# Half of the C products of a state-space recurrence moved into TensorE products with diagonal blocks

**Trace summary.** The page is one execution under the profiler, slowest core; times in us unless marked ns, Lnnn a source line. Parts: engine busy times, 40 slices in busy tenths (PEclk is TensorE's granted clock), DMA queues, the critical chain, the costliest instruction groups (busy, mean ns, idle before and its releaser), DMA issues.

```text
span 1475.4 us, 17941 instructions
## 1 busy us (share of the span) xinstructions
PE 1273.3 (86%) x6708; PEld 604.6 (41%) x6708; DVE 1008.8 (68%) x1295; ACT 526.2 (36%) x928; POOL 775.7 (53%) x834
## 2 busy tenths in 40 slices
PE   7899999988487877997478788999999999899978
PEld 3545444542132333342133333553545543444564
DVE  3477762556999999656999999273467762533992
ACT  2046554112644444105444443112046554122320
POOL 5344433410799999302999999143234433521233
PEclk9999999999598898996789899999799999999979
DMA  6670000301500000005100000303550000234301
GB/s 185 177 168 3 3 2 2 93 22 44 222 14 8 7 14 8 22 29 208 44 7 8 14 1 0 68 24 74 112 113 2 3 2 2 86 100 136 109 3 57
DMA packets 90901, 80.91 MB, mean 55 GB/s; under 512 B 29920, under 2 KB 78432, under 8 KB 88640
## 3 DMA queue, kind: packets, MB, share of 16 engines
q1 hardware_dynamic: 85824, 73.09, 17.8%
q10 hardware_dynamic: 3456, 6.29, 1.2%
q0 software_dynamic: 1536, 0.40, 0.1%
HBM read 62.79 MB, written 16.58 MB: 54 GB/s over the span
## 4 chain that ended last, share of the span: by engine, by line
PE 53%; POOL 28%; DVE 12%; issue 4%; ACT 3%; DMA 1%; SPq 0%; DVEq 0%; POOLq 0%; ACTq 0%
POOL arena L1083 12%; PE PS L1322 6%; POOL Wg L1083 6%; PE PS L399 5%; PE PS L323 5%; PE PS L355 5%; POOL arena L1055 4%; PE PS L386 4%; PE PS L935 4%; PE PS L914 3%; PE PS L767 3%; PE PS L633 3%; POOL Wg L1055 3%; PE PS L427 2%; DVE nmf L501 2%
## 5 line engine op out<-in xcount | busy, mean ns | idle before, releaser
L501 DVE TENSOR_REDUCE nmf<-PS 128x1 f32<-128x384 f32 (+3 forms) x352 | 203.7, 636 | 44.4 <-PE PS L357 44.3
L473 ACT ACTIVATE arena<-PS 128x1024 f32<-128x1024 f32 (+3 forms) x256 | 172.3, 707 | 146.3 <-PE PS L386 145.9
L965 PE MATMUL PS<-arena,ident 128*128 128x512 f32 x336 | 174.1, 655 | 49.1 <-POOL arena L1055 49.1
L1083 POOL TENSOR_TENSOR arena<-arena 128x1024 f32<-128x1024 f32 x84 | 195.8, 2354 | 2.2 <-DVE arena L1157 1.4
L591 POOL TENSOR_SCALAR_AFFINE_SELECT arena<-arena 128x256 f32<-128x256 f32 x256 | 103.0, 408 | 174.4 <-ACT arena L473 155.7
L1036 ACT ACTIVATE PS<-arena 128x511 f32<-128x511 f32 x256 | 165.7, 679 | 49.8 <-DVE arena L1168 29.7
L965 PE MATMUL PS<-Wg,ident 128*128 128x512 f32 x176 | 100.9, 715 | 74.3 <-DVE Wg L1172 37.6
L355 PE MATMUL PS<-arena 96*128 96x384 bf16 (+3 forms) x512 | 131.5, 307 | 10.2 <-DVE arena L492 4.8
L1168 DVE TENSOR_TENSOR_SCAN PS<-PS,arena 128x1024 f32<-128x1024 f32 x54 | 123.4, 2284 | 10.1 <-POOL arena L1083 9.3
L965 PEld LDWEIGHTS PS<-arena,ident 128*128 128x128 f32 x336 | 68.2, 209 | 148.2 <-issue 77.5
L914 PE MATMUL PS<-XT,arena 128*128 128x512 f32 x256 | 124.8, 603 | 0.0
(11 more groups left out here) (180 smaller groups left out, 2237.6 us busy)
## 6 DMA issues: line engine op xcount, KB each, us to landing
arena<-bc_dram SPq DMA_DIRECT2D x16, 1024.0 KB, 12.2
arena<-in_m_win SPq DMA_DIRECT2D x32, 256.0 KB, 2.7
split_q<-arena SPq DMA_DIRECT2D x48, 128.0 KB
arena<-split_q SPq DMA_DIRECT2D x16, 384.0 KB, 5.0
heads_qkv<-arena ACTq DMA_DIRECT2D x24, 256.0 KB, 2.6
arena<-heads_qkv SPq DMA_DIRECT2D x80, 64.0 KB, 2.8
arena<-split_q SPq DMA_DIRECT2D x16, 256.0 KB, 6.0
X<-in_x SPq DMA_DIRECT2D x4, 512.0 KB, 5.8
```

Of the source, the lines that this page charges most:

```text
L473: nc.scalar.activation(PT[:, v % 2, 2 * pair:2 * pair + 2, 0:w], PS[:, 2 + u % 2 * 2:4 + u % 2 * 2, 0:w], ACT.Exp, scale=SCALE).then_inc(m ...
L501: nc.vector.tensor_reduce(nmf[:, g % 2, qt, h:h + n], PS[:, ABANKS[a % NA], 0:n * (qt + 1) * P].rearrange("p (h n) -> p h n", h=n), AX.X, ...
L965: last = nc.tensor.matmul(PS[:, 4 + k % 2, :], ident[:, :], chunk_buffer(q)[:, e, :], start=False, stop=c == NCH - 1 and e == 1)
L1083: nc.gpsimd.tensor_tensor(chunk_buffer(q), dtu[:, k % 2, :].unsqueeze(1).broadcast_to([P, 2, SEQ]), Bbc[:, 2 * c:2 * c + 2, :], ALU.mult). ...
```

**Timings so far.**

| what | value |
| --- | --- |
| time, median of 3 runs | 1480.22 us (1477.73 to 1480.39) |
| the profiled execution's own time | 1477.21 us |
| its span | 1475.4 us |
| busy PE / DVE / ACT / POOL | 86% / 68% / 36% / 53% |
| chain that ended last, by engine | PE 53%, POOL 28%, DVE 12%, issue 4%, ACT 3% |
| POOL L1083 (u), all 128 of them | 300.4 us |
| POOL L591 affine select of 128x256 f32 (attention), mean | 408 ns |

**Task.**

```python
# L0_attn_b, 2 batches, 512 tokens, 1024 channels (8 tiles of 128), 16 states per channel
x, gate = split(hidden_states @ W_in.T)
x = silu(causal_conv(x))                       # 4 taps
ts, Bm, Cm = rms(split(x @ W_x.T))             # 32, 16, 16 columns
dt = softplus(ts @ W_dt.T + b_dt)
def step(state, inp):                          # state: 1024 x 16
    dA = exp(dt_t[..., None] * A)
    state = state * dA + (dt_t * u_t)[..., None] * B_t[:, None, :]
    y = einsum('bdn,bn->bd', state, C_t)
y = (y + x * D) * silu(gate)
return y @ W_out.T
```

**Change tried.** In chunks 0, 2, 4 and 6 nobody multiplies the state by C. TensorE turns the state of each of the chunk's two indices (four 128x128 transposes into bank 7), ScalarE copies it into SBUF, and TensorE then multiplies each turned 128x128 block, as the weights, by a 128x128 diagonal block of C, which puts the product back in the channel-by-token form and adds it into bank 4 or 5 (eight small matmuls for a chunk). GpSimd keeps the product of chunk 5 alone, VectorE those of 1, 3 and 7. Once per batch GpSimd turns the broadcast C of the four TensorE chunks into diagonal blocks by an affine select of 128x1024. The scan of a TensorE chunk writes to SBUF, so the first column of its decay banks keeps its zero. Gates are projected in chunks 4 to 7 into bank 6 alone, and their tanh moves into the next tile. The turned states lie in the buffers of two FFN operands, which are loaded again for the second FFN.

```diff
@@ -821,27 +822,56 @@
         ssT = at(8704, 512)[0:64, :]
         bc_dram = nc.dram_tensor("bc_dram", [BATCH, 2 * NSTATE, SEQ], F32, kind="Internal").ap()
         NCH = NSTATE // 2
-        POOL_C = (1, 4, 6)
+        PE_C, POOL_C, DVE_C = (0, 2, 4, 6), (5,), (1, 3, 7)
         C_BEHIND = 3
+        SCANS = NCH * DTILES
+        hT = [Wbt[:, :], bias_f[:, :]]
+
+        def among(chunks, q):
+
+            return q // NCH * len(chunks) + sum(c in chunks for c in range(q % NCH))
+
+        def on_pe(q):
+            return q % NCH in PE_C
 
         def on_pool(q):
             return q % NCH in POOL_C
 
-        def products_on_pool(q):
-
-            return q // NCH * len(POOL_C) + sum(c in POOL_C for c in range(q % NCH))
-
         def wait_product(eng, q):
 
             if on_pool(q):
-                eng.wait_ge(mm_["hc_p"], products_on_pool(q + 1))
+                eng.wait_ge(mm_["hc_p"], among(POOL_C, q + 1))
             else:
-                eng.wait_ge(mm_["hc_d"], q + 1 - products_on_pool(q + 1))
-
-        def wait_products(eng, q):
-
-            eng.wait_ge(mm_["hc_p"], products_on_pool(q))
-            eng.wait_ge(mm_["hc_d"], q - products_on_pool(q))
+                eng.wait_ge(mm_["hc_d"], among(DVE_C, q + 1))
+
+        def scan_steps(b):
+
+            lo, hi = SCANS * b, SCANS * (b + 1)
+            steps = []
+            for q in range(lo, hi + 2):
+                if q < hi and q % NCH == 0:
+                    steps.append(("skip", q // NCH, 0))
+                if q < hi and on_pe(q):
+                    steps.append(("turn", q, 0))
+                if lo < q <= hi and on_pe(q - 1):
+                    steps.append(("turn", q - 1, 1))
+                if lo <= q - 2 < hi:
+                    steps.append(("back" if on_pe(q - 2) else "sum", q - 2, 0))
+                if q < hi and q % NCH >= NCH - KC:
+                    steps.append(("gate", q, q % NCH - (NCH - KC)))
+            return steps
+
+        REL = [(kind, q, e) for b in range(BATCH) for kind, q, e in scan_steps(b) if kind in ("turn", "sum")]
+
+        def turned(q, e):
+            return REL.index(("turn", q, e)) + 1
+
+        def released(q):
+            return turned(q, 1) if on_pe(q) else REL.index(("sum", q, 0)) + 1
+
+        def state_done(eng, q):
+
+            eng.wait_ge(mm_["rel"], released(q))
 
         MRING = [("in", 0, i) for i in range(DTILES)]
         for b in range(BATCH):
...
@@ -901,8 +939,8 @@
 
             def free(R):
                 if R >= 2:
-                    pe.wait_ge(m["prj_free"], R - 1)
-                return PS[:, 6 + R % 2, :]
+                    pe.wait_ge(m["prj_free"], R if "gate" in (MRING[R][0], MRING[R - 1][0]) else R - 1)
+                return prj_bank(R)
 
             def project_step(kind, b, i, k):
                 R, n = slot(kind, b, i), WIN.index((kind, b, i))
...
@@ -952,21 +990,38 @@
                         pe.wait_ge(m["z_free"], b * DTILES + i - 3)
                     nc.tensor.matmul(PS[:, i % 4, :], Wdt[0:DT_RANK, i * P:i * P + P], ssT[0:DT_RANK, :],
                                      start=True, stop=True).then_inc(m["z_ps"], 1)
-                for i in range(DTILES):
-                    k = b * DTILES + i
-                    if k >= 2:
-                        pe.wait_ge(m["yg"], k - 1)
-                    pe.wait_ge(m["diag"], k + 1)
-                    nc.tensor.matmul(PS[:, 4 + k % 2, :], diag[:, k % 2, :], xs_[b][:, i, :], start=True, stop=False)
-                    for c in range(NCH):
-                        q = k * NCH + c
+                for kind, q, e in scan_steps(b):
+                    if kind == "skip":
+                        k = q
+                        if k >= 2:
+                            pe.wait_ge(m["yg"], k - 1)
+                        pe.wait_ge(m["diag"], k + 1)
+                        nc.tensor.matmul(PS[:, 4 + k % 2, :], diag[:, k % 2, :], xs_[b][:, k % DTILES, :], start=True, stop=False)
+                        continue
+                    k, c = q // NCH, q % NCH
+                    if kind == "gate":
+                        project_step("gate", b, k % DTILES, e)
+                    elif kind == "turn":
+                        pe.wait_ge(m["scn"], q + 1)
+                        pe.wait_ge(m["hct"], 2 * among(PE_C, q) + e)
+                        for tt in range(NTB):
+                            last = nc.tensor.transpose(PS[:, 7, tt * P:tt * P + P],
+                                                       chunk_buffer(q)[:, e, tt * P:tt * P + P], ident[:, :])
+                        last.then_inc(m["rel"], 1)
+                    elif kind == "back":
+                        pe.wait_ge(m["cdiag"], b * len(PE_C) + PE_C.index(c) + 1)
+                        pe.wait_ge(m["hct"], 2 * among(PE_C, q + 1))
+                        for n in range(2):
+                            for tt in range(NTB):
+                                last = nc.tensor.matmul(PS[:, 4 + k % 2, tt * P:tt * P + P], hT[n][:, tt * P:tt * P + P],
+                                                        Cbc[:, 2 * c + n, tt * P:tt * P + P], start=False, stop=False)
+                        last.then_inc(m["back"], 1)
+                    elif kind == "sum":
                         wait_product(pe, q)
-                        for e in range(2):
-                            last = nc.tensor.matmul(PS[:, 4 + k % 2, :], ident[:, :], chunk_buffer(q)[:, e, :],
-                                                    start=False, stop=c == NCH - 1 and e == 1)
-                        last.then_inc(m["y"], 1)
-                        if c < KC:
-                            project_step("gate", b, i, c)
+                        for n in range(2):
+                            last = nc.tensor.matmul(PS[:, 4 + k % 2, :], ident[:, :], chunk_buffer(q)[:, n, :],
+                                                    start=False, stop=c == NCH - 1 and n == 1)
+                        last.then_inc(m["rel"], 1)
                 pe.wait_ge(m["yg"], DTILES * (b + 1))
                 for t in range(NTB):
                     output(b, t)
...
@@ -986,9 +1041,21 @@
 
             def skip_term(k):
                 if k >= 2:
-                    act.wait_ge(m["y"], NCH * (k - 1))
+                    state_done(act, NCH * (k - 1) - 1)
                 i = k % DTILES
                 nc.scalar.activation(diag[:, k % 2, :], ident[:, :], ACT.Identity, scale=Dp[:, i:i + 1]).then_inc(m["diag"], 1)
+
+            def copy_turned(q, e):
+                act.wait_ge(m["rel"], turned(q, e))
+                act.wait_ge(m["back"], among(PE_C, q))
+                nc.scalar.copy(hT[e], PS[:, 7, :]).then_inc(m["hct"], 1)
+
+            def gate_tanh(b, i):
+                R = slot("gate", b, i)
+                act.wait_ge(m["prj_ps"], R + 1)
+                if b * DTILES + i:
+                    act.wait_ge(m["yg"], b * DTILES + i)
+                nc.scalar.activation(tz, prj_bank(R), ACT.Tanh, scale=0.5).then_inc(m["tz"], 1)
 
             act.wait_ge(m["par"], 8 * DMA)
             act.wait_ge(consts, CONSTS)
...
@@ -1026,24 +1093,28 @@
                     act.wait_ge(m["dt"], k + 1)
                     for c in range(NCH):
                         q = k * NCH + c
-                        if q >= 2 and on_pool(q - 2):
+                        if q >= 2 and (q - 2) % NCH not in DVE_C:
                             act.wait_ge(m["scn"], q - 1)
                         elif q >= 2:
                             wait_product(act, q - 2)
-                            if q % (NCH * DTILES) >= 2:
+                            if q % SCANS >= 2:
                                 nc.scalar.copy(PS[:, q % 2 * 2:q % 2 * 2 + 2, 0:1], h_zero.unsqueeze(2))
                         for e in range(2):
                             last = nc.scalar.activation(PS[:, q % 2 * 2 + e, 1:SEQ], dt_[:, i, 1:SEQ], ACT.Exp,
                                                         scale=Aneg[:, i, 2 * c + e:2 * c + e + 1])
                         last.then_inc(m["dA"], 1)
+                        for e in range(2):
+                            if q - 2 - e >= SCANS * b and on_pe(q - 2 - e):
+                                copy_turned(q - 2 - e, e)
                         if c == 4 and k + 1 < BATCH * DTILES:
                             skip_term(k + 1)
-                        if c == NCH - 1:
-                            R = slot("gate", b, i)
-                            act.wait_ge(m["prj_ps"], R + 1)
-                            if k:
-                                act.wait_ge(m["yg"], k)
-                            nc.scalar.activation(tz, PS[:, 6 + R % 2, :], ACT.Tanh, scale=0.5).then_inc(m["tz"], 1)
+                        if c == 2 and i:
+                            gate_tanh(b, i - 1)
+                for q in range(SCANS * (b + 1), SCANS * (b + 1) + 2):
+                    for e in range(2):
+                        if on_pe(q - 2 - e):
```

(43 more changed lines are left out.)

**After the run.** The edit hardly moved the run time (-0.48%).

The kernel after took 1472.25 us (median of 8 runs, 1467.58 to 1476.48), the kernel before 1479.82 us (8 runs, 1476.96 to 1481.83). The ratio is 0.9952 with a 95% interval of 0.9936 to 0.9968: faster by 0.5%, 7.6 us, where 36 us were forecast.

The account below looks back on a forecast made before the run. GpSimd bounded the recurrence before, VectorE would after: 8 x 23.3 = 186 us plus some 5 us makes a stage 191 us, not 211. Two batches save 40 us, less 4 us for stalls: 1444 us, range 1429 to 1466 us.

Parts of the forecast that it names:

- That GpSimd bounded the recurrence, and would fall from 27.1 to 22.4 us a tile: In the recurrence, GpSimd was the limit before; losing two products a tile takes it from 27.1 to 22.4 us.
- That VectorE would need 23.3 us a tile, and so set the pace: In the recurrence after the change, VectorE needs 23.3 us a tile and sets the pace, with little over GpSimd.
- That TensorE stays off the path: In each tile, TensorE gains 64 small operations, about 8 us, loses 8 large ones, and does not limit the recurrence.
- That 4 us in all cover the waits of decays behind copies: In ScalarE's queue, decays wait behind copies that wait for transposes; 4 us in all was allowed for such stalls.
- That filling and draining cost some 5 us a batch: At the ends of each batch's recurrence stage, filling and draining add some 5 us to 8 x 23.3 us.
- That the affine selects, about 6.5 us a batch, fall off the path: On GpSimd, four selects per batch cost perhaps 6.5 us, mostly while VectorE finishes dt or has u in hand.
- The way to a slower kernel: In the turned chunks, the one-bank round trip makes a tile 29 us, the kernel 1522 us; slower by over 0.2%: 0.07.

**Why the prediction was wrong.**

**Main cause.** The change was forecast at 1444 us and took 1472.25 us because ScalarE's copy of a turned state waits until TensorE has finished the eight small products of the chunk before, and the next decays stand behind that copy in ScalarE's queue. VectorE, which then sets the pace, waits 2.43 us in a tile (1.84 + 0.59), and a tile takes 25.49 us instead of about 23. With a second pair of buffers for the turned states, and all the work kept, the tile took 23.35 us and the kernel 1447.15 us: 25.1 of the 28 us that were missing (23.8 us if each is taken against the kernel before of its own series).

**That GpSimd bounded the recurrence, and would fall from 27.1 to 22.4 us a tile:** right. It was busy for 209.8 of 211 us before (a tile took 26.7 us), and for 22.2 us of a tile after.

**That VectorE would need 23.3 us a tile, and so set the pace:** right as a sum (22.8 us busy), wrong as the pace, which was 25.49 us. The most loaded engine sets the pace if the others can run ahead of it; here they could not, and with the second pair of buffers, where they could, the tile took 23.35 us.

**That TensorE stays off the path:** this is one of the two steps that failed, and its term was mis-sized too. The prediction priced 64 small operations at the 0.60 us of four transposes, 8 us in all; by that row alone they come to 16 x 0.60 = 9.6 us. Transposes cost about that (0.44 to 0.66 us for four), but the eight small products of a chunk, which multiply 32-bit data in two records each, take 1.79 us, so the 64 cost about 11.4 us (4 x 1.79 + 8 x 0.53). Against the eight 0.86 us products that went, TensorE gained 4.5 us of work a tile by that count (its busy time rose by less, from 20.9 to 22.9 us, with the granted clock at 0.87 before and 1.00 after), and it was busy for 22.9 of 25.5 us; the chain of waits ran on it for 15.8 us at a stretch. Still its load alone was not the limit: with 2.5 us a tile of gate projection left out, the kernel took 1462.18 us, only 10.1 us less, and TensorE had five waits of 0.82 to 0.99 us in a tile where it had three.

**That 4 us in all cover the waits of decays behind copies:** the other step that failed. That decays stand behind copies was foreseen, but the copies were thought to wait for transposes. The wait that counted was another one, for the small products that still read the buffers the copy writes over; and the term was off by nearly ten times: in the two recurrences VectorE waited for decays for 36.8 us in all, 30 times (two rows of its waits from 395 to 925 us, 34.4 and 2.4 us). The order was a part of it: with ScalarE making the decays ahead of one such copy (and of the gate's tanh) in each tile, the kernel took 1461.39 us, 10.9 us less. The Trainium skill says in "Perfetto Trace Analysis", section "Tensor Engine Instruction (MATMUL, LD_WEIGHTS)", that ScalarE, VectorE and GpSimd take their instructions strictly in order; the trace agrees: ScalarE idled for 3.52 us at the copy with decays behind it whose inputs were ready.

**That filling and draining cost some 5 us a batch:** too small. The drain alone, from VectorE's last product to the first output product, is 9.1 and 9.4 us, where it was 4.3 us. TensorE has two gate steps, a chunk of small products and the sums still to do there, and the tanh of the last gate comes behind the gate steps. With no turned chunks but gates and tanh moved as in the change it was 6.7 and 6.0 us, and the kernel took 1483.74 us, slower than before by 0.42%.

**That the affine selects, about 6.5 us a batch, fall off the path:** nearly. They took 1.54 us for the first of a batch and 1.09 us for each of the other three, 4.8 us a batch, and the waits of VectorE's scans put down to GpSimd were two, 2.8 us together (1.90 and 0.95 us, each in the second tile of a batch); whether the selects caused them was not tested.

**The way to a slower kernel,** 1522 us by a round trip through one bank that takes 7.3 us for a pair of chunks, was the right kind of loss at the wrong strength, 25.5 us a tile or 6.4 us a pair, and without the reuse of the buffers, which cost the most.

**What to carry to other kernels.**

When work is levelled over three engines until each is busy for about 22.5 us of a round, the sum of the busiest no longer tells the time: draw the round through the queues, with every buffer that one engine must give back before the next may write, and ask what stands behind a blocked instruction in its in-order queue. A copy that waits for the reader of its old contents wants a second buffer before it wants less work: here that was worth 25 us, against 10 us for a tenth less work on TensorE. Price a small product from a small product of the same type, not from a transpose of the same shape.

**What the runs showed of the hardware that was not expected.**

A 128x128 transpose of 32-bit data is one record, and four of them take 0.44 us where the small products follow at once; a 128x128 product of 32-bit data is two records, and eight products take 1.79 us, 0.22 us each, twice as long as a transpose.

The first chunks of a batch ran at the lower of TensorE's two clocks. TensorE idled for 16.3 us before them, the granted clock is 0.50 of the full 2.4 GHz (1.2 GHz) from 388 to 406 us and 1.00 from 408 us on, and the same eight records took 1.91 us at the lower and 1.06 us at the full clock, as its timeline after shows:

```profile
396.87 1.12 PE L1008 MATMUL PS<-ident,Wg 128*128 128x128 f32 x4 [16.28 <-DVE Wg L1242]
...
403.63 1.91 PE L1016 MATMUL PS<-arena,Wbt 128*128 128x128 f32 x8
...
410.69 1.06 PE L1016 MATMUL PS<-arena,Wbt 128*128 128x128 f32 x8
```

VectorE waited 1.22 us for decays in that first tile, at 409.54 us. In the steady tile shown the clock is 1.00, where it was 0.87 in a tile before the change.
